# The second attention of a hybrid layer: queries and keys spread on chip to 64 rows per head, and a causal mask by a minimum on the exponentials

**Profiler page.** One profiled execution on the slowest core, in us unless ns is written; L12 is line 12 of the kernel. 1 busy time (PEld: TensorE's weight loads), 2 busy tenths in 40 slices (PEclk: granted clock), 3 DMA queues, 4 the chain that ended last, 5 costly groups with the idle time before them and its releaser, 6 DMA issues.

```text
span 552.9 us, 8761 instructions; the slowest of 8 cores (544.2 to 552.9 us)
## 1 busy us (share of the span) xinstructions
PE 445.7 (81%) x3042; PEld 232.8 (42%) x3072; DVE 353.8 (64%) x1111; ACT 279.3 (51%) x423; POOL 88.2 (16%) x104
## 2 busy tenths in 40 slices
PE   0866868999999999999989998999764342488778
PEld 0432322333333333334324677889432100155577
DVE  3686879998989999999803465354555454453133
ACT  2572324566757676666776462161778201065532
POOL 9300110231414141404021000000500000000000
PEclk9895679999999999999999999999889566598879
DMA  7233101020101020110000000000014251000000
GB/s 189 74 92 102 52 21 32 7 72 5 60 20 56 21 53 26 39 38 4 0 3 1 1 1 0 1 1 1 15 43 92 82 111 67 21 3 3 1 2 19
DMA packets 27659, 19.75 MB, mean 36 GB/s; under 512 B 14560, under 2 KB 25696, under 8 KB 27424
## 3 DMA queue, kind: packets, MB, share of 16 engines
q1 hardware_dynamic: 26304, 18.74, 12.3%
q10 hardware_dynamic: 1312, 0.46, 0.3%
HBM read 14.65 MB, written 4.33 MB: 34 GB/s over the span
## 4 chain that ended last, share of the span: by engine, by line
PE 54%; DVE 17%; ACT 9%; DMA 9%; issue 8%; SPq 3%; ACTq 0%; DVEq 0%
PE PS L1329 15%; PE PS L1236 11%; PE PS L1203 8%; PE PS L1220 8%; DVE mx L861 5%; DMA KT_B<-scratch_k 4%; DVE masked L855 3%; DVE parts L749 2%; ACT parts L558 2%; PE PS L1458 2%; DMA w_qkv_a<-in_w_qkv_a 2%; PE PS L1446 2%; SPq L418 2%; PE PS L1244 2%; ACT attn_mem L562 1%
## 5 line engine op out<-in xcount | busy, mean ns | idle before, releaser
L613 ACT ACTIVATE work<-PS 128x1024 f32<-128x1024 f32 (+1 forms) x192 | 146.9, 811 | 84.6 <-PE PS L1220 83.4
L855 DVE CUSTOM_DVE_ANT_0 masked<-PS,mask_wide 128x128 bf16<-128x128 f32 (+3 forms) x256 | 112.8, 485 | 14.8 <-PE PS L1203 13.2
L1203 PE MATMUL PS<-KT,QT 96*128 96x512 bf16 (+3 forms) x384 | 111.2, 350 | 7.7 <-DVE mx L861 3.1
L1220 PE MATMUL PS<-QT,KT 128*128 128x512 bf16 (+3 forms) x360 | 87.9, 330 | 5.2 <-DMA QT<-mT 2.0
L861 DVE TENSOR_REDUCE mx<-PS 128x1 f32<-128x512 f32 x128 | 83.0, 684 | 7.8 <-PE PS L1203 7.2
L1236 PE MATMUL PS<-work,V 128*32 128x512 f32 (+3 forms) x768 | 82.8, 504 | 0.6 <-POOL work L513 0.2
L513 POOL TENSOR_SCALAR_AFFINE_SELECT work<-work 128x512 f32<-128x512 f32 x64 | 40.7, 635 | 224.3 <-ACT work L613 224.3
L1203 PEld LDWEIGHTS PS<-KT,QT 96*128 96x128 bf16 x384 | 32.5, 100 | 89.2 <-DVE mx L855 39.0
L1220 PEld LDWEIGHTS PS<-QT,KT 128*128 128x128 bf16 x384 | 35.3, 100 | 31.1 <-ACT work L613 7.0
L1432 PE MATMUL PS<-KT_B,QT_B 128*128 128x512 bf16 x42 | 19.4, 556 | 25.4 <-DMA KT_B<-scratch_k 24.3
L1329 PE MATMUL PS<-xnT_high,w_high 128*128 128x512 f32 (+1 forms) x96 | 35.9, 374 | 0.9 <-DVE xnT_low L803 0.6
(11 more groups left out here) (130 smaller groups left out, 691.3 us busy)
## 6 DMA issues: line engine op xcount, KB each, us to landing
scratch_a<-attn_mem SPq DMA_DIRECT2D x4, 512.0 KB, 3.3
w_piece<-in_w_gate_up SPq DMA_DIRECT2D x8, 256.0 KB, 2.5
QT<-scratch_a SPq DMA_DIRECT2D x16, 96.0 KB
scratch_k<-attn_mem SPq DMA_DIRECT2D x8, 192.0 KB, 3.6
KT_B<-scratch_k SPq DMA_DIRECT2D x2, 576.0 KB
x<-in_x SPq DMA_DIRECT2D x2, 512.0 KB, 8.9
QT<-scratch_a SPq DMA_DIRECT2D x16, 64.0 KB
w_piece<-in_w_down SPq DMA_DIRECT2D x4, 256.0 KB, 2.7
```

The source lines that it names most:

```text
L613: nc.scalar.activation(PT[:, step % 3, 2 * half:2 * half + 2, off:NT], PS[:, 2 * half:2 * half + 2, off:NT], ACT.Exp, scale=SCALE_A).then_ ...
L855: last = nc.vector.tensor_tensor_reduce(out=masked[:, (len(UNITS) * g + n) % 2, x0 * w:(x0 + 1) * w], in0=PS[:, bank, x0 * w:(x0 + 1) * w] ...
L1203: last = nc.tensor.matmul(dst, QT[0:MAX_ROW, g % 3, i // CHUNK, h, i % CHUNK * P:(i % CHUNK + 1) * P], KT[0:MAX_ROW, g, k0:k0 + w], start= ...
L1220: last = nc.tensor.matmul(PS[:, h, off:NT], KT[:, g, j * P:(j + 1) * P], QT[:, g % 3, c, h, off:NT], start=True, stop=True)
```

**Starting point.**

- time, median of 3: 554.37 us
- profiled execution, its own time: 554.62 us
- span of its slowest core (core 2): 552.9 us
- spans of the 8 cores: 544.2 to 552.9 us
- mean granted TensorE clock, 8 cores: 0.904 to 0.916
- busy: PE: 445.7 us, 81%
- busy: VectorE (DVE): 353.8 us, 64%
- busy: ScalarE (ACT): 279.3 us, 51%
- busy: GpSimd (POOL): 88.2 us, 16%

**Computes.**

```python
x = x + attn_a(layernorm(x), wq, wk, wv, wo)        # x (2, 1024, 256), 32 heads of 8, 8 key heads, rope
x = x + ffn(layernorm(x), w_gate_up, w_down)        # 1024 inner, silu(gate) * up
x = x + attn_b(layernorm(x), Wq, bq, Wk, bk, Wv, bv, Wo, bo)
x = x + ffn(layernorm(x), w_gate_up, w_down)

def attn_b(X, Wq, bq, Wk, bk, Wv, bv, Wo, bo):      # H = 16 heads of 16
    scale = 1 / sqrt(sqrt(16))
    Q = (X @ Wq.T + bq).reshape(B, S, H, 16) * scale
    K = (X @ Wk.T + bk).reshape(B, S, H, 16) * scale
    V = (X @ Wv.T + bv).reshape(B, S, H, 16)
    scores = where(tril, einsum('bqhd,bkhd->bhqk', Q, K), -inf)
    out = einsum('bhqk,bkhd->bqhd', softmax(scores), V).reshape(B, S, 256)
    return out @ Wo.T + bo
```

**Modification.** The queries and keys of the second attention stay on chip. They are projected transposed, with 128 features on the partitions, and split into a high and a low float32r part. A matmul with a matrix of ones and zeros (`pick`) spreads each pair of heads to 64 rows per head: three blocks of 16 for the parts, and one block whose first two rows are ones on the key side and the negated row maximum on the query side. VectorE adds the maxima, transposed by TensorE, to the spread queries. The causal mask is no matmul any more: VectorE takes the minimum of the diagonal block of the exponentials and a table `cap` (3.0e38 where allowed, 0 elsewhere). The tiles' transpositions, the projections and some scores are ordered among the last gate and up products and the last down projection of the first feed-forward, by one list that all engines follow.

```diff
+def attention_b_plan():
+    def pairs(g, units):
+        return [("S", g, n) for n in units[::2]]
+    def spread_keys(c, f):
+        return [("k", c, f * HP + i) for i in range(HP)]
+    beside_down = [("K", 0, 0), ("Q", 0, 0), ("V", 0, 0), ("q", 0, 0)] + spread_keys(0, 0)
+    beside_down += [("D", 0, 0), ("K", 0, 1), ("Q", 0, 1), ("V", 0, 1), ("N", 0, 4)] + pairs(0, EARLY_MB)
+    beside_down += [("D", 0, 1), ("X", 0, 4), ("q", 0, 1)] + spread_keys(0, 1)
+    beside_down += [("N", 0, 5), ("D", 0, 2), ("V", 0, 2), ("X", 0, 5)] + pairs(1, EARLY_MB) + [("N", 0, 6), ("D", 0, 3), ("X", 0, 6)]
+    rest = [("V", 0, 3)] + pairs(2, EARLY_MB) + [("N", 0, 7), ("X", 0, 7), ("Q", 1, 0), ("K", 1, 0)] + pairs(3, EARLY_MB)[:1]
+    rest += [("q", 1, 0), ("Q", 1, 1)] + pairs(3, EARLY_MB)[1:]
+    late = [pairs(g, LATE_MB) for g in range(GROUPS_B)]
+    rest += spread_keys(1, 0)[:2] + late[0][:1] + [("q", 1, 1), ("K", 1, 1)] + late[0][1:2] + spread_keys(1, 0)[2:] + late[0][2:]
+    rest += [("G", 0, 0)] + late[1][:1] + [("M", 0, 0)]
+    last = spread_keys(1, 1)
+    extra = {(0, 0): last[:2], (0, 1): [("V", 0, 4), ("V", 0, 5)], (0, 3): [("V", 0, 6), ("V", 0, 7)], (0, 5): last[2:],
+             (1, 4): [("R", 0, 0)], (1, 6): [("R", 0, 1)]}
+    pieces = 2 * J_PAIRS
+    for g in range(GROUPS_B):
+        more = (late[g + 1][1:] if g + 1 < GROUPS_B else [])
+        for j in range(pieces):
+            rest.append(("T", g, j))
+            rest += extra.get((g, j), [])
+            before, j2 = divmod(g * pieces + j - 2, pieces)
+            if before >= 0 and j2 % 2 == 0:
+                rest.append(("Z", before, j2 // 2))
+            before, j2 = divmod(g * pieces + j - 3, pieces)
+            if before >= 0 and j2 % 2 == 0:
+                rest.append(("W", before, j2 // 2))
+            if more and j % 2 == 0:
+                rest.append(more.pop(0))
+                if not more:
+                    rest.append(("G", 0, g + 1))
+            if j == 1 and g > 0:
+                rest.append(("C", 0, g - 1))
+            if j == 3 and g > 0:
+                rest.append(("O", 0, g - 1))
+            if j == 7 and g + 1 < GROUPS_B:
+                rest += late[g + 2][:1] if g + 2 < GROUPS_B else []
+                rest.append(("M", 0, g + 1))
+    g = GROUPS_B - 1
+    rest += [("Z", g, J_PAIRS - 1), ("W", g, J_PAIRS - 1), ("C", 0, g), ("O", 0, g)]
+    return beside_down, rest
...
+                def high(piece):
+                    kind, c, f = piece
+                    before = 2 * c + f - 2
+                    if kind == "K" and before >= 0:
+                        act.wait_ge(q.k_out, KEYS_B["k", before // 2, before % 2 * HP + HP - 1] + 1)
+                    elif before >= 0:
+                        act.wait_ge(q.q_out, QUERIES_B["q", before // 2, before % 2] + 1)
+                    act.wait_ge(q.split_in, SPLIT_B[piece] + 1)
+                    dst, _, n = split_of(piece)
+                    kind = int(kind == "K")
+                    nc.scalar.activation(dst, PS[:, BANKS_B[piece][0], 0:n], ACT.Identity,
+                                         bias=bias_cols[:, kind, f:f + 1]).then_inc(q.high, 1)
+                def keys(c, p):
+                    act.wait_ge(q.k_out, KEYS_B["k", c, p] + 1)
+                    nc.scalar.activation(K_B[c][:, p, :], PS[:, BANKS_B["k", c, p][0], :], ACT.Identity,
+                                         bias=ones_rows[:, 0:1]).then_inc(q.k_done, 1)
+                def queries(o, f):
+                    act.wait_ge(q.q_out, QUERIES_B["q", o, f] + 1)
+                    nc.scalar.activation(Q_B[:, f * HP:(f + 1) * HP, o * P:(o + 1) * P],
+                                         PS[:, BANKS_B["q", o, f][0], :].rearrange("p (i t) -> p i t", i=HP),
+                                         ACT.Copy).then_inc(q.q_done, 1)
+                def exponentials(g, n):
+                    pair, h0, bank = n // 2, n % 2 * 2, n % 2 * 2
+                    off = 2 * pair * OWN_ROWS
+                    wait(act, s.pv_done, J_PAIRS * g + pair - 2)
+                    act.wait_ge(s.st_ready, 2 * J_PAIRS * g + n + 1)
+                    src = PS[:, bank:bank + 2, :].rearrange("p h (j q) -> p (h j) q", j=2)
+                    dst = PT_B[:, (J_PAIRS * g + pair) % 3, h0:h0 + 2, :, :].rearrange("p h j q -> p (h j) q")
+                    nc.scalar.activation(dst[:, :, off:OWN], src[:, :, off:OWN], ACT.Exp,
+                                         scale=SCALE_B).then_inc(s.exp_done, 1)
...
+            def attention_b(s, q, f, ln):
+                def tile_done(u):
+                    t = CHUNK + u
+                    add_to_x(f.x_added, f.y_ready, ln, x, PS[:, 6 + u % 2, 0:DIM], t)
+                    stats_of(f.x_added, ln, x, t)
...
+                def low(piece):
+                    f, kind = piece[2], int(piece[0] == "K")
+                    high, dst, n = split_of(piece)
+                    dve.wait_ge(q.high, SPLIT_B[piece] + 1)
+                    nc.vector.scalar_tensor_tensor(out=dst, in0=PS[:, BANKS_B[piece][0], 0:n],
+                                                   scalar=bias_cols[:, kind, f:f + 1],
+                                                   in1=high.bitcast(F32), op0=ALU.add,
+                                                   op1=ALU.subtract).then_inc(q.low, 1)
...
+                def add_max(g):
+                    dve.wait_ge(s.mT_ready, g + 1)
+                    own = Q_B[:, 2 * g:2 * g + 2, :]
+                    nc.vector.tensor_tensor(own, own.bitcast(F32),
+                                            PS[:, BANKS_B["M", 0, g][0], :].rearrange("p (a t) -> p a t", a=2),
+                                            ALU.add).then_inc(s.q_max, 1)
+                def mask_weights(g, pair):
+                    wait(dve, s.exp_done, 2 * J_PAIRS * g + 2 * pair + 2)
+                    for j in (2 * pair, 2 * pair + 1):
+                        off = j * OWN_ROWS
+                        t = PT_B[:, (J_PAIRS * g + pair) % 3, :, j % 2, off:off + OWN_ROWS]
+                        nc.vector.tensor_tensor(t, t, cap[:, :].unsqueeze(1).broadcast_to([P, HG, OWN_ROWS]),
+                                                ALU.min).then_inc(s.masked, 1)
...
+                        if q is not None and c == chunks - 1 and m >= 5:
+                            transpose_tile_b(q, m - 5)
...
+                def keys(c, p):
+                    f, i = divmod(p, HP)
+                    high, low, _ = split_of(("K", c, f))
+                    pe.wait_ge(q.low, SPLIT_B["K", c, f] + 1)
+                    bank = BANKS_B["k", c, p][0]
+                    nc.tensor.matmul(PS[:, bank, :], picked(0, i), high, start=True, stop=False)
+                    last = nc.tensor.matmul(PS[:, bank, :], picked(1, i), low, start=False, stop=True)
+                    last.then_inc(q.k_out, 1)
...
+                def scores(g, first):
+                    pair = 2 * g + UNITS_MB[first][2] // 2
+                    for i in range(2):
+                        o, half, h = UNITS_MB[first + i]
+                        wait(pe, q.q_done, QUERIES_B["q", o, pair // HP] + 1)
+                        wait(pe, q.k_done, KEYS_B["k", half, pair] + 1)
+                        nc.tensor.matmul(PS[:, BANKS_B["S", g, first][i], :], Q_B[rows_of(i), pair, o * P:(o + 1) * P],
+                                         K_B[half][rows_of(i), pair, :], start=True, stop=True).then_inc(s.s_ready, 1)
...
-                        last = nc.tensor.matmul(PS[:, bank, q0 + off:q0 + off + OWN_ROWS], ident_b[:, :],
-                                                mask_cols[:, :], start=False, stop=True)
...
+                def scores_T(g, n):
+                    pair, h0, bank = n // 2, n % 2 * 2, n % 2 * 2
+                    if (g, n) == (0, 0):
+                        for b, last in enumerate(BEFORE_B["T"]):
+                            if last[0] == "S":
+                                pe.wait_ge(s.s_reduced, SCORES_B[last[1], last[2] + BANKS_B[last].index(b)] + 1)
+                            else:
+                                for sem, value in released(last):
+                                    pe.wait_ge(sem, value)
+                    if n == 0:
+                        pe.wait_ge(s.q_max, g + 1)
+                    p = 2 * g + n % 2
+                    pe.wait_ge(q.k_done, KEYS_B["k", pair // 2, p] + 1)
+                    wait(pe, s.exp_done, 2 * J_PAIRS * g + n - 1)
+                    for j in (2 * pair, 2 * pair + 1):
+                        at, off = j % 2 * OWN, j * OWN_ROWS
+                        keys_at = slice(j % CHUNK * P, (j % CHUNK + 1) * P)
+                        for i in range(2):
+                            last = nc.tensor.matmul(PS[:, bank + i, at + off:at + OWN], K_B[j // CHUNK][rows_of(i), p, keys_at],
+                                             Q_B[rows_of(i), p, off:OWN], start=True, stop=True)
...
+                    wait(pe, q.v_read, 2 * pair + 2)
```

(206 more changed lines are left out.)

496 lines of the change are left out of this document (186 added, 310 removed).

**Forecast.** No engine bound the stage for long before; what is left was taken as mostly TensorE's. TensorE's 85 us plus 28 us of relay gave 113 in place of 149, so 554.4 less 36 gave 519 us, range 503 to 538.

**Effect.** The edit saved 5.7% of the run time.

The changed kernel takes 521.72 us, the median of 4 runs (520.51 to 528.16), against 554.56 us before: the ratio is 0.943, with a 95% interval of 0.935 to 0.951. The profiled execution took 521.75 us; the span of its slowest core, again core 2, is 519.7 us. Its cores take 513.5 to 519.7 us at a mean granted clock of 0.911 to 0.934.

The account below looks back on a forecast made before the run.

Parts of the forecast that it names:

- The trip of 41 us, alone on the chain: Second attention's split queries and keys going to DRAM and back, 435.55 to 476.21 us; claimed alone on the chain and removed.
- The sum of the new stage: First feed-forward's last down projection to the attention result's last transposition: 85 us plus 28 us, 113 in place of 149.
- 85 us of TensorE's work: Same stage: down projection 12, projections 18 plus 2, spreading 11, scores 12, transposed scores and weighing 22, transpositions 8.
- 28 us of relay: Same stage: handing work between the engines, bank by bank, put at 28 us as an estimate.
- VectorE was forecast at some 67 us: Same stage: 48 maxima of 0.7 to 0.8 us, about 37, and some 30 of other work; less than TensorE.
- the transposed scores and the weighing: Attention's last part, 485.49 to 522.81 us before: 37 us less 15.7 us of mask matmuls, 22 us.
- The strongest way to the other side: From the down projection on, lower clock and float32r as slow as float32: 85 becomes 145, total 578 us; slower 0.06.

**Why the total came out as forecast, and one term of the sum did not.**

**The result.** The forecast was 519 us, 503 to 538, and 521.7 us were measured, against 554.6 before. The main cause is that the queries and keys of the second attention no longer go to DRAM and back: with that trip alone taken off the path of the kernel before (its loads served with other data, early), the kernel took 533.8 us in place of 556.0, 22 of the change's 33 us. TensorE was busy for 92.3 us from the last gate and up product of the first feed-forward to the end of the second attention, before and after; its idle time there fell from 57 to 19 us.

**"The trip of 41 us, alone on the chain."** The forecast read the stretch of 435.55 to 476.21 us as the trip of queries and keys to DRAM and back. That was the right cause, and the forecast did not book its 41 us as the gain: it summed the new stage anew, 113 us in place of 149. A forecast by the chain alone would have said about 514 us. The trip was worth 22 us, since VectorE had 16.56 us of maxima to do under it, and this work came to light: where the trip was taken away, 24 us remained with VectorE busy for 21.5.

**The sum of the new stage.** From the last gate and up product to the attention's end, 111.4 us were measured, and 113 forecast. It was said as 85 us of TensorE's work and 28 us of relay, the time in which TensorE waits for the other engines; TensorE is busy for 92.3 of them and idle for 19.1. So the total held by luck in part: the work was 7 us too small and the relay, an estimate that named no rows, 9 too large. VectorE was forecast at some 67 us and was busy for 60.1.

**The failed step: the transposed scores and the weighing.** The forecast took them as 22 us: the 37 us that the kernel before spent on them, less the 15.7 us of its 128 mask matmuls. This took the masks' busy time in the profile as time on TensorE's path. Matmuls overlap: the group's mean of one is 187 ns, but from a mask's start to the next start it is 30 ns at the upper clock level and 70 ns at the lower, so 128 masks took an estimated 4 to 9 us. The changed kernel's scores, weighing and transpositions of the result take 26.5 us of TensorE, counted from start to start (12.2, 12.5 and 1.8), 4.5 of the 7 us by which the work was too small. With the minimum put in the masks' place alone, the kernel before went from 554.5 to 557.5 us (ratio 1.005, 1.002 to 1.008): what the masks gave back was lost again, 2.7 us of it as the weighing's waits for the minimum; the rest was not taken apart. The Trainium skill, in "TensorE: Matmul & The Clock Gate", section "Wait — 56ns, not 53.3ns?", says that two matmuls never start less than about 25 ns apart, however narrow they are; the trace agrees with its 30 ns for 32 columns.

**What the forecast did not see: the layout of 64 rows per head needs the minimum.** With the masks put back as bfloat16 matmuls of 128 rows between its scores of 64 rows, and no minimum, the changed kernel takes 578.1 us, 56 us more than without them and 24 us more than the kernel before. Each turn from 64 to 128 rows and back exposes the weight loads: at the clock's lower level a score with its mask takes 0.46 to 0.59 us from start to start and a score of 256 columns alone 0.19; at the upper level it is 0.37 and 0.08. The 56 us also hold the clock, which was at its lower level for most of the time from the first transposed scores on (0.52 granted over 110 us). With the masks in float32r, the scores' own type, it was 601.5 us, so the change of type is not the reason; masks of 64 rows were not run. The Trainium skill, in "TensorEngine Tiling (Array Packing)", section "Key Properties", says that changing the tiling mode, not just the tile, drains the engine; both runs with masks agree, as each weight load there begins only with its own matmul. So the minimum is worth less than nothing in the kernel before, and 56 us in the layout of 64 rows per head.

**The strongest way to the other side did not come.** It was 578 us, by a clock at its lower level from the down projection on and narrow float32r matmuls as slow as float32 ones. The granted clock was 0.88 over the 111 us, against 0.78 over the 149 us before (0.58 under the trip), and 8 narrow float32r scores of 240 columns on average took 0.65 us at the upper level. That the masks' matmuls in this layout also gave 578 us is chance; it is another mechanism.

**What the other 11 us are.** This stays open in the main. With the down projection put ahead in one piece the changed kernel took 525.3 us, 3.5 us more, not clear of the measurement's interval. The rest, some 8 us by subtraction, is a balance: the splitting in ten units through ScalarE and VectorE (50 us, with TensorE busy for 29) is gone, and spreading, added maxima and a longer last stage (52.3 us against 40.9) came in. No run took these apart.

**What to carry to other kernels.**

Before booking a wait that stands alone on the chain, look at what the other engines do under it: here VectorE's 16.6 us of the 41 came back, and 22 us were won. Price a narrow matmul by the distance between starts in the timeline, not by the mean of its group. When a head's rows are cut to 64, take every 128-row matmul out from between the 64-row ones; putting them in runs of one shape may do as well, but was not run here.

**What the runs showed of the hardware.**

- With turns between matmuls of 64 and of 128 rows, a score and its bfloat16 mask took 0.46 us (32 columns) to 0.59 us (192) from start to start at the lower clock level and 0.37 us (128) at the upper, and with a float32r mask 0.83 us (256 columns, lower level); a score without turns took 0.19 us (256 columns, lower level) or 0.08 us (upper). In the trace the weight load of each begins only with its own matmul (528.83, 529.28 and 529.42 us).
- Two scores of 64 rows in different halves of the rows overlap. In the changed kernel four of 512 columns went by in 0.66 us on the chain, where one key-spreading matmul of 128 rows and 512 columns takes 0.23 us, which makes 0.92 for four, both at the upper clock level. The first line is the spreading, the second the four scores.

```profile
400.36 0.23 PE PS L1561
...
404.91 0.66 PE PS L1593 x4
```

- The granted clock can stay at its lower level (1.2 GHz) although TensorE is shown busy: with the turns between 64 and 128 rows it was 0.52 over 110 us, of which 107 count as busy. Ahead of that TensorE had been busy for 8 of 10 us at 0.60.

```profile
430.00:440.00 10.00, 7.85 (x25) 4.73 (x25) 3.71 (x12) 2.40 (x3) 0.00 (x0) 0.60 0.00 0
...
435.00:545.00 110.00, 107.37 (x562) 68.62 (x565) 22.07 (x64) 25.89 (x39) 0.00 (x0) 0.52 0.00 1
```

- Copies from DRAM to DRAM of 2 x 768 KB and 2 x 192 KB, issued in the queue among the loads of the first attention, moved the last down projection of the first feed-forward by 10 us; the profile's page has the 16 DMA engines at 7 tenths and 186 GB/s in the slice that holds them. Behind the last load of the first attention the same copies did not move it: it began at 371.99 us, against 373.98 before.
